# Prologue rebuilt around the turned chunks, maxima with a lead of two, expert tiles written out

## The chip, the cores and the metric

One core of a Trainium2 chip runs the kernel. The metric is the device time of one execution in microseconds (us), lower is better; a kernel's time is the median of its runs.

## The reference

x is 32 sequences of 256 tokens of width 128. Each token is normalised, and three terms are added to x: windowed attention (16 heads of 8, each query sees itself and the 31 keys before it), a shared gated layer, and one of 16 experts, the one with the largest router logit.

```
xn = layernorm(x)
attn: Q, K, V = xn @ Wq.T + bq, ...;  scores = Q K^T / sqrt(8), -inf outside (col <= row) & (row - col < 32)
      softmax(scores) @ V -> @ Wo.T + bo
ffn:  logits = xn @ w_router.T; top 1 of 16; masked = sigmoid(logit) * xn for that expert
      expert = (up * silu(gate)) @ down_proj[e];  shared = silu(xn @ w_gate.T) * (xn @ w_up.T) @ w_down.T
out = x + attn + shared + expert
```

All of it is computed in fp32 or in sums of bf16 parts that come to the same.

## The kernel before

Each engine has its own instruction stream, written out by hand, and the streams meet at semaphores. The tokens are worked in 16 chunks of 512, which are also the 16 pairs of sequences ("batches" 2i and 2i + 1).

**Prologue.** For chunk c SyncE loads x. VectorE takes the moments (`take_stats`), GpSimd the reciprocal deviation `rstd` (a power, `rstd_done`), VectorE normalises (`norm`, L1016). TensorE turns the chunk into a bank (`turn_chunk`, L733), ScalarE copies it to `chunkT` and stores it to `xnT_keep` in memory (`take_xnT`, L584 and L587). TensorE computes 16 logits a token (`route_chunk`, L741), ScalarE copies them (`take_logits`, L592). After chunk 11 VectorE fills all four buffers `stack` with the mask's rows (`mask_stack`, L1043). Queries and keys of pair 0 are projected from chunks loaded back from memory (`project`, L762); ScalarE writes each once in bf16 and once in fp32 (`take_qk`, L617 and L618), and VectorE splits them into three bf16 parts (`split`). SyncE moves the parts into a `stack` by six transfers a batch (`stack_parts`, L403). `take_qk` of pair 1 overwrites `parts` and so waits for `stack_loaded` of batches 0 and 1.

**Scores twice.** `first_scores(n, unit)` (L789) computes 64 columns a query block from `stack[n % 4]` in four units, two banks taking turns. VectorE takes the negated maxima (`take_first`, L1161), splits them (`split_max`), TensorE turns them (`turn_max`), ScalarE copies them to `maxT` (`take_max`, L624), and SyncE writes them into three rows of the stack (`stack_max`, L408). Then `second_scores` (L802) yields score minus maximum, ScalarE takes the exponential (L650), and `add_values` (L823) multiplies with V.

**Loop.** Batch n has 16 items j. At odd j up to 7 the first scores of batch n + 1 are computed; at j = 10 its maxima are turned. The other work (q, k, v, gate, up, turning back, the sum) shares two banks in the order of `shared_bank_order`. `over_pairs` writes out pairs 0, 1, 14, 15 and loops six times over two pairs. SyncE's queue in one pair: `load_xnT(i+2)` (L391), `stack_max(2i+1)`, `stack_parts(2i+4)`, `stack_max(2i+2)`, `stack_parts(2i+5)`, `store_rest(i-1)`. `stack_parts(n)` waits until batch n - 4 has had its second scores. GpSimd scatters the rows by expert into `sorted_keep` during the loop and adds the bias.

**Experts.** 80 tiles of 128 sorted rows. SyncE loads tile s into a ring of 8 (`load_row`, L461) once the send of tile s - 8 has landed (`y_sent`). TensorE turns it (L944), multiplies with the expert's weights (L967), whose number it reads into a register (`load_expert_of`), turns the product (L950) and multiplies again (L957); ScalarE and VectorE stand between. GpSimd adds the tile to `out` by an indirect transfer (`send_back`, L557) from a ring of 4 results. `over_sorted` writes out the first 8 and the last 8 tiles and loops eight times over 8. After the loop over batches, GpSimd waits for all stores of `out` before its first send.

Of the kernel before, what the change touches and what calls it, by code (L numbers as in the profile page):

```python
# [32 lines left out]
P = 128  # L33
# [5 lines left out]
SLOTS = 4  # L39
# [5 lines left out]
SORTED = TILES + EXPERTS  # L45
EPS = 1e-5
# [13 lines left out]
NORM_BEFORE = 12  # L60
# [8 lines left out]
UNITS = 4  # L69

# [21 lines left out]
def shared_uses_after(n, j):  # L92
# [17 lines left out]
def shared_bank_order():  # L110

    order = [("q", 0, 0), ("k", 0, 0), ("q", 1, 0), ("k", 1, 0), *FIRST_USES, ("max", 0, 0)]
# [54 lines left out]
def build(nc, x, wq, bq, wk, bk, wv, bv, wo, bo, wr, wgu, wdn, wg, wu, wd, cst, mask_q, mask_k, tok, out):  # L167
    ctx = ExitStack()
    with ctx:
# [54 lines left out]
        mean, rstd = sb("mean", [P, TILES]), sb("rstd", [P, TILES])  # L224
# [27 lines left out]
        late, late2 = (stack[b][:, :, :, :].rearrange("p h c n -> p (h c n)").bitcast(F32) for b in range(2))  # L252
        ring = late[:, 0:8 * ROW].rearrange("p (r c) -> p r c", c=ROW)
# [5 lines left out]
        e_y = late[:, 3500:3500 + 4 * D].rearrange("p (r c) -> p r c", c=D)  # L259

        chunkT = [dn_sb[:, b * PAIR:(b + 1) * PAIR] for b in range(2)]


        bank = [ctx.enter_context(nc.psum_tensor(f"bank{b}", [P, 512], F32)) for b in range(8)]
        first_bank, second_bank, att_bank, shared_bank = bank[0:2], bank[2:4], bank[4:6], bank[6:8]

# [7 lines left out]
        xn_done, xn_turned, xnT_done = sem("xn_done"), sem("xn_turned"), sem("xnT_done")  # L274
        xnT_stored = [sem(f"xnT_stored{b}") for b in range(2)]
# [17 lines left out]
        row_loaded = [sem(f"row_loaded{r}") for r in range(8)]  # L293
# [3 lines left out]
        y_sent = [sem(f"y_sent{r}") for r in range(4)]  # L297
# [49 lines left out]
        def over_sorted(eng, emit):  # L347

            for s in range(8):
                emit(s, None)  # L350
            with eng.Fori(0, SORTED // 8 - 2) as turn:
                for s in range(8, 16):
                    emit(s, turn * 8)
            for s in range(SORTED - 8, SORTED):
                emit(s, None)
# [5 lines left out]
        def plus(value, ahead, factor=1):  # L361
            return value if ahead is None else value + (ahead if factor == 1 else ahead * factor)

        def wait_count(eng, s, value, ahead):
            if ahead is not None or value > 0:
                eng.wait_ge(s, plus(value, ahead))
# [3 lines left out]
        def _(sp):  # L370
            def load_x(c, b, runtime):
                to = x_res[:, bass.ds(c * PT, PT), :] if runtime else x_res[:, c * PT:c * PT + PT, :]
                src = x_by_chunk[bass.ds(c, 1), :, :, :].rearrange("a p k d -> (a p) k d") if runtime else x_by_chunk[c]
                sp.dma_start(to, src).then_inc(x_loaded[b], 16)


            for c in range(4):
                load_x(c, c, False)
            with sp.Fori(1, PAIRS // 4) as k:
                for b in range(4):  # L380
                    sp.wait_ge(x_loaded[b], k * 16)
                    pass_wait(sp)
                    load_x(k * 4 + b, b, True)
# [9 lines left out]
            def stack_parts(n, step):  # L393
# [7 lines left out]
                for row, q_part, k_part in zip(PART_ROWS, Q_PARTS, K_PARTS):  # L401
                    both = parts[:, q_part:3 + k_part + 1:3 + k_part - q_part, half:half + SEQ]
# [21 lines left out]
            for n in range(2):  # L424
                sp.wait_ge(stacks_masked, n + 1)
                stack_parts(n, plain)
            for b in range(2):
                sp.wait_ge(xnT_stored[b], 16 * (PAIRS // 2))
            sp.wait_ge(stacks_masked, SLOTS)
            for n in range(2, SLOTS):  # L430
                stack_parts(n, plain)
            stack_max(0, plain)

            def pair(i, step):
                if i + 2 < PAIRS:
# [4 lines left out]
                if i + 1 < PAIRS:  # L440
                    stack_max(2 * i + 2, step)
# [882 lines left out]
```

## Time and profile before

| | us |
|---|---|
| median of 3 runs | 785.89 (781.77 to 788.15) |
| profiled execution | 781.12, its span 779.3 |
| TensorE busy, matmul | 634.6 |
| VectorE busy | 415.0 |
| ScalarE busy | 365.4 |
| GpSimd busy | 307.7 |
| mean granted clock of TensorE | 0.936 |

The span runs from the first to the last instruction. Busy times lie beside each other, so they don't add up to the span. A matmul's end is modelled, so TensorE is not at its peak where it counts as busy. PE is TensorE's matmul, PEld its weight load, DVE VectorE, ACT ScalarE, POOL GpSimd, SP SyncE; a q behind the name is the engine's sequencer.

### The profile page before, as it was taken

Reading aid. Unit: us, or ns where it says so; the run is one execution under the profiler, and the core shown is the slowest. Engines: PE = TensorE matmul, PEld = TensorE weight load, DVE = VectorE, ACT = ScalarE, POOL = GpSimd, SP = SyncE. Lnnn points to the kernel's source line nnn. Section 1 sums busy time; section 2 is a strip of 40 time slices with the busy share of each in tenths; the row PEclk is TensorE's granted clock in tenths of the full one; section 3 lists DMA queues with packets and bytes.
Section 4 is the critical chain, followed back from the end, with each engine's and each line's share of the span. In section 5 each row is a group of like instructions: output and inputs, shape, how many; then the busy total and the mean of one; then the engine's idle time right before and its main releaser. Section 6 shows DMA issues by size and latency. Waiting matters only on the chain.

```text
span 779.3 us, 25892 instructions
## 1 busy us (share of the span) xinstructions
PE 634.6 (81%) x9044; PEld 412.5 (53%) x9045; DVE 415.0 (53%) x1064; ACT 365.4 (47%) x978; POOL 307.7 (39%) x335
## 2 busy tenths in 40 slices
PE   4956238798888988887988989898998889898893
PEld 3944125455545646555664665564664555555552
DVE  7981429686443644544645555465451555554552
ACT  2322016466444554554555546555664444444441
POOL 4751000107741450632523304213310677777775
PEclk9995659999989989998999999999999999999998
DMA  9414269424744445354364353354311344444440
GB/s 277 174 56 95 34 123 204 117 52 105 161 100 93 95 116 106 85 126 89 98 124 94 72 109 64 75 89 84 74 29 39 55 60 63 60 60 62 60 60 5
DMA packets 113439, 70.99 MB, mean 91 GB/s; under 512 B 9728, under 2 KB 106624, under 8 KB 113344
## 3 DMA queue, kind: packets, MB, share of 16 engines
q1 hardware_dynamic: 82512, 43.69, 27.6%
q0 software_dynamic: 15696, 15.10, 11.0%
q10 hardware_dynamic: 15136, 10.78, 5.4%
q8 instruction: 78, 1.28, 0.7%
q14 instruction: 17, 0.14, 0.1%
HBM read 21.26 MB, written 23.36 MB: 57 GB/s over the span
## 4 chain that ended last, share of the span: by engine, by line
PE 40%; DMA 12%; issue 10%; DVE 7%; SPq 4%; ACT 2%; POOL 1%; POOLq 0%; DVEq 0%; ACTq 0%
PE bank L802 7%; PE bank L823 6%; DMA xnT<-xnT_keep 5%; PE bank L967 5%; PE bank L775 5%; DMA out<-stack 3%; SPq L403 3%; PE bank L789 3%; PE bank L853 3%; DMA stack<-sorted_keep 2%; PE bank L762 2%; PE bank L957 2%; DVE neg_max L1161 2%; PE bank L850 2%; PE bank L768 1%
## 5 line engine op out<-in xcount | busy, mean ns | idle before, releaser
L650 ACT ACTIVATE probs<-bank 128x320 f32<-128x320 f32 (+1 forms) x512 | 194.3, 411 | 188.2 <-PE bank L802 185.7
L802 PE MATMUL bank<-stack 123*128 123x160 bf16 (+1 forms) x1024 | 136.6, 234 | 49.6 <-DMA stack<-maxT 29.5
L526 POOL TENSOR_TENSOR x_res<-x_res,bo_sb 128x512 f32<-128x512 f32 x16 | 21.2, 1327 | 346.7 <-DVE x_res L1192 346.7
L802 PEld LDWEIGHTS bank<-stack 123*128 123x128 bf16 x1024 | 78.5, 100 | 144.2 <-issue 62.5
L1161 DVE TENSOR_REDUCE neg_max<-bank 128x8 f32<-128x512 f32 x128 | 88.1, 689 | 112.5 <-PE bank L789 110.1
L557 POOL DMA_INDIRECT out<-stack x80 | 124.3, 1554 | 43.3 <-issue 31.3
L823 PE MATMUL bank<-probs,v_sb 128*18 128x160 f32 (+1 forms) x2048 | 116.2, 299 | 0.1
L967 PE MATMUL bank<-gu_sb,stack 128*128 x160 | 85.0, 614 | 0.3 <-ACT stack L699 0.2
L518 POOL DMA_INDIRECT sorted_keep<-send,slot x64 | 67.7, 1057 | 27.9 <-issue 14.6
L1250 DVE SCALAR_TENSOR_TENSOR stack<-stack,bank 128x256 f32<-128x256 f32 x80 | 33.7, 422 | 76.7 <-ACT stack L707 74.1
L789 PE MATMUL bank<-stack 120*32 120x64 bf16 x4096 | 62.1, 198 | 4.3 <-issue 4.3
L789 PEld LDWEIGHTS bank<-stack 120*32 120x32 bf16 x4096 | 58.9, 99 | 11.7 <-issue 7.6
L707 ACT ACTIVATE stack<-bank 128x256 f32<-128x256 f32 x80 | 30.7, 384 | 52.2 <-PE bank L967 52.2
L823 PEld LDWEIGHTS bank<-probs,v_sb 128*18 128x18 f32 x2048 | 34.9, 97 | 32.0 <-issue 3.5
L957 PE MATMUL bank<-dn_sb,stack 128*128 x320 | 51.6, 284 | 0.1
L950 PEld LDWEIGHTS bank<-cst_sb,stack 128*128 128x128 f32 x160 | 18.9, 140 | 59.3 <-issue 30.0
L1037 DVE TENSOR_TENSOR q<-q,parts 128x512 f32<-128x512 f32 x16 | 11.1, 694 | 60.3 <-ACT q L618 60.3
L1199 DVE SCALAR_TENSOR_TENSOR gated<-th,bank 128x512 f32<-128x512 f32 x32 | 21.8, 682 | 39.8 <-ACT th L642 36.0
L957 PEld LDWEIGHTS bank<-dn_sb,stack 128*128 128x128 f32 x320 | 41.8, 190 | 1.7 <-issue 0.3
L853 PE MATMUL bank<-wd_sb,hT 128*128 128x128 f32 x256 | 39.9, 280 | 0.0
L950 PE MATMUL bank<-cst_sb,stack 128*128 128x128 f32 x160 | 31.5, 279 | 9.6 <-issue 8.6
L775 PE MATMUL bank<-xnT,wg_sb 128*128 128x512 f32 x64 | 36.0, 645 | 1.9 <-DVE x_res L1192 1.4
(119 smaller groups left out, 1003.3 us busy)
## 6 DMA issues: line engine op xcount, KB each, us to landing
stack<-parts SPq DMA_DIRECT2D x192, 128.0 KB
sorted_keep<-blank ACTq DMA_DIRECT2D x10, 528.0 KB, 6.6
stack<-sorted_keep SPq DMA_DIRECT2D x80, 66.0 KB, 2.0
x_res<-in_x SPq DMA_DIRECT2D x16, 256.0 KB, 4.8
xnT_keep<-dn_sb ACTq DMA_DIRECT2D x16, 256.0 KB, 3.8
xnT<-xnT_keep SPq DMA_DIRECT2D x16, 256.0 KB, 6.4
gu_sb<-in_wgu POOLq DMA_DIRECT2D x16, 256.0 KB
out<-x_res SPq DMA_DIRECT2D x15, 256.0 KB
```

The source lines that it names most:

```text
L518: nc.gpsimd.indirect_dma_start(sorted_dram, bass.IndirectOffsetOnAxis(slot[:, t:t + 1].bitcast(U32), 0), send[:, b, k, :], None, bounds_ch ...
L557: nc.gpsimd.indirect_dma_start(out, bass.IndirectOffsetOnAxis(ring[:, s % 8, D:D + 1].bitcast(U32), 0), e_y[:, s % 4, :], None, bounds_che ...
L650: act.activation(probs[:, j % 4, :, 0:width], second_bank[j % 2][:, :].rearrange("p (u w) -> p u w", u=2)[:, :, 0:width], ACT.Exp).then_in ...
L775: nc.tensor.matmul(shared_bank[b][:, :], w[:, f * P:(f + 1) * P], xnT[i % 2][:, :], start=True, stop=True).then_inc(shared_out[b], 1)
L789: last = nc.tensor.matmul(first_bank[unit % 2][blk * WINDOW:(blk + 1) * WINDOW, k * BAND:(k + 1) * BAND], stack[n % SLOTS][0:ROWS_Q, h, 0, ...
L802: last = nc.tensor.matmul(second_bank[j % 2][:, u * 256:u * 256 + width], stack[n % SLOTS][0:ROWS_K, h, 1, k0:k0 + P], stack[n % SLOTS][0: ...
L823: last = nc.tensor.matmul(att_bank[n % 2][row:row + 2 * (DH + 1), col:col + width], values[:, place * (DH + 1):(place + 2) * (DH + 1)], pr ...
L853: last = nc.tensor.matmul(into, hT[:, i % 2, f, at:at + P], wd_sb[:, f * D:(f + 1) * D], start=False, stop=(f == 1))
L950: last = nc.tensor.transpose(att_bank[s % 2][:, f * P:(f + 1) * P], e_h[:, s % 2, f * P:(f + 1) * P], ident)
L957: last = nc.tensor.matmul(shared_bank[s % 2][:, 0:D], e_hT[:, s % 2, f * P:(f + 1) * P], dn_sb[:, bass.ds(experts[s] * (2 * D) + f * D, D) ...
L967: nc.tensor.matmul(first_bank[s % 2][:, :], rowT[:, s % 2, :], gu_sb[:, bass.ds(experts[s] * (2 * F), 2 * F)], start=True, stop=True).then ...
L1161: nc.vector.tensor_reduce(neg_max[:, n % 2, side, GROUPS * half:GROUPS * (half + 1)], first_bank[unit % 2][:, :].rearrange("p (h w) -> p h ...
```

## The change

**Prologue.** ScalarE normalises, as `x * rstd + shift` with two pointer operands; GpSimd makes `shift = -mean * rstd` in one more operation. Pairs 0 and 1 are projected from `chunkT` while it is there (`project_first`, after chunks 1 and 2). Pair 0's parts have a buffer of their own, so `take_qk` waits for the stacks only from pair 2 on. VectorE masks stacks 0 and 1 after chunk 3's moments and 2 and 3 after chunk 11's, and splits pairs 0 and 1 after chunks 5 and 9. TensorE computes the first scores of batches 0 and 1 behind chunks 13 and 15. The chunk loops are written out.

**Maxima.** First scores and maxima run for batch n + 2 instead of n + 1; SyncE's queue has a new order.

**Experts.** All 80 tiles are written out. The ring has 16 rows (in stack 2, so the loads wait for batch 30's second scores, not 29's), the results 8. One read of an expert number a tile, without bounds check.

```diff
+RING = 16
-NORM_BEFORE = 12
+MASKS_AT, FIRST_SPLIT_AT, SECOND_SPLIT_AT, REST_MASKS_AT = 3, 5, 9, 11
+FIRST_AT, SECOND_AT = 13, 15
+MAX_LEAD = 2
...
-        of = n + 1 if POST[j] == "max" else n - 1
+        of = n + MAX_LEAD if POST[j] == "max" else n - 1
...
         @block.sync
...
-            for n in range(2):
-                sp.wait_ge(stacks_masked, n + 1)
-                stack_parts(n, plain)
+            sp.wait_ge(stacks_masked, 2)
+            stack_parts(0, plain)
+            stack_parts(1, plain)
+            sp.wait_ge(stacks_masked, SLOTS)
+            stack_parts(2, plain)
+            stack_max(0, plain)
             for b in range(2):
                 sp.wait_ge(xnT_stored[b], 16 * (PAIRS // 2))
-            sp.wait_ge(stacks_masked, SLOTS)
-            for n in range(2, SLOTS):
-                stack_parts(n, plain)
-            stack_max(0, plain)
+            stack_max(1, plain)
             def pair(i, step):
                 if i + 2 < PAIRS:
                     load_xnT(i + 2, step)
-                stack_max(2 * i + 1, step)
+                if i + 1 < PAIRS:
+                    stack_parts(2 * i + 3, step)
+                    stack_max(2 * i + 2, step)
                 if i + 2 < PAIRS:
                     stack_parts(2 * i + 4, step)
-                if i + 1 < PAIRS:
-                    stack_max(2 * i + 2, step)
-                if i + 2 < PAIRS:
-                    stack_parts(2 * i + 5, step)
                 if i >= 1:
                     store_rest(i - 1, step)
+                if i + 1 < PAIRS:
+                    stack_max(2 * i + 3, step)
...
         @block.gpsimd
...
-                nc.gpsimd.tensor_copy(mean[:, t], moments[:, c % 4, :, 0])
-                nc.gpsimd.tensor_tensor(rstd[:, t], var_eps[:, :], neg_half[:, :], ALU.pow).then_inc(rstd_done, 1)
+                nc.gpsimd.tensor_scalar(neg_mean[:, t], moments[:, c % 4, :, 0], -1.0, 0.0, ALU.mult, ALU.add)
+                own.link(nc.gpsimd.tensor_tensor(rstd[:, t], var_eps[:, :], neg_half[:, :], ALU.pow))
+                nc.gpsimd.tensor_tensor(shift[:, t], neg_mean[:, t], rstd[:, t], ALU.mult).then_inc(rstd_done, 1)
...
         @block.scalar
...
+            def norm(c):
+                act.wait_ge(rstd_done, c + 1)
+                if c >= 2:
+                    act.wait_ge(xn_turned, c - 1)
+                for k in range(PT):
+                    t = c * PT + k
+                    last = act.activation(xn[c % 2][:, k, :], x_res[:, t, :], ACT.Identity, bias=shift[:, t:t + 1], scale=rstd[:, t:t + 1])
+                last.then_inc(xn_done, 1)
...
-                    if i >= 1:
+                    if i >= 2:
                         for n in (2 * i - 2, 2 * i - 1):
                             step.wait(act, stack_loaded[n % SLOTS], 96 * (n // SLOTS + 1), 48)
...
+            for c in range(PAIRS):
+                norm(c)
+                if c >= 1:
+                    take_xnT(c - 1)
+                if c >= 2:
+                    take_logits(c - 2)
+                if c in (3, 7):
+                    for what in "qk":
+                        take_qk(what, (3, 7).index(c), plain)
+                if c == FIRST_AT + 1:
+                    take_max(0, plain)
+            take_xnT(PAIRS - 1)
+            take_logits(PAIRS - 2)
+            take_max(1, plain)
+            take_logits(PAIRS - 1)
...
         @block.tensor
...
+            for c in range(PAIRS):
+                turn_chunk(c)
+                if c >= 1:
+                    route_chunk(c - 1)
+                if c == 1:
+                    pe.wait_ge(weights_loaded, 16 * 12)
+                    pe.wait_ge(prepared, 1)
+                if c in (1, 2):
+                    for what in "qk":
+                        project_first(what, c - 1)
+                if c in (FIRST_AT, SECOND_AT):
+                    n = (FIRST_AT, SECOND_AT).index(c)
+                    for unit in range(UNITS):
+                        first_scores(n, unit, plain)
+                    turn_max(n, plain)
+            route_chunk(PAIRS - 1)
+            for b in range(2):
+                pe.wait_ge(xnT_loaded[b], 16)
+            for use in FIRST_USES:
+                shared_use(*use, plain)
+            pe.wait_ge(att_cleared, 1)
...
         @block.vector
...
+            for c in range(PAIRS):
+                take_stats(c)
+                if c == 2:
+                    dve.wait_ge(weights_loaded, 16 * 12)
...
+                if c == MASKS_AT:
+                    dve.wait_ge(masks_loaded, 32)
+                    mask_stack(0)
+                    mask_stack(1)
+                if c == FIRST_SPLIT_AT:
+                    split(0, plain)
+                if c == SECOND_SPLIT_AT:
+                    split(1, plain)
+                if c == REST_MASKS_AT:
+                    mask_stack(2)
+                    mask_stack(3)
+            for n in range(2):
+                for unit in range(UNITS):
+                    take_first(n, unit, plain)
+                split_max(n, plain)
...
+            def load_row(s):
+                if s >= RING:
+                    sp.wait_ge(y_sent[s % 8], 16 * ((s - RING) // 8 + 1))
+                sp.dma_start(ring[:, s % RING, :], by_tile[s]).then_inc(row_loaded[s % RING], 16)
```

## Rows read from the trace of the kernel before

**Rows 1.** Windows: length, busy us of PE, PEld, DVE, ACT, POOL (instructions), clock, DMA, GB/s
```profile
0.00:68.00 68.00, 45.70 (x208) 40.16 (x213) 50.70 (x208) 16.70 (x37) 35.62 (x62) 0.91 0.58 166
68.00:85.50 17.50, 8.94 (x145) 5.01 (x144) 6.87 (x15) 3.62 (x6) 0.00 (x0) 0.78 0.14 26
85.50:109.50 24.00, 0.27 (x2) 0.13 (x2) 3.63 (x7) 0.38 (x1) 0.00 (x0) 0.51 0.48 78
109.50:594.90 485.40, 426.41 (x7960) 274.25 (x7960) 267.27 (x591) 266.83 (x692) 145.60 (x191) 0.95 0.46 99
```

**Rows 2.** Timeline, 73 to 110 us: start, length, instruction [idle before and releaser]
```profile
73.31 0.69 ACT L617 ACTIVATE parts<-bank,bqs 128x512 bf16<-128x512 f32 x1 [8.64 <-DMA stack<-parts]
...
84.14 0.68 DVE L1161 TENSOR_REDUCE neg_max<-bank 128x8 f32<-128x512 f32 x1
...
89.48 6.21 SPq L403 DMA_DIRECT2D stack<-parts  x8
...
109.53 0.71 PE L802 MATMUL bank<-stack 123*128 123x160 bf16 x4 [23.40 <-DMA stack<-maxT]
```

**Rows 3.** Waits of TensorE from 109.6 to 594.9 us: total, times, longest
```profile
PE bank L802 <- DMA stack<-maxT: 29.5, 7, 23.4
...
PE bank L762 <- DMA xnT<-xnT_keep: 12.6, 6, 3.2
```

**Rows 4.** Timeline, the expert tiles: GpSimd's first and last send, two tiles on TensorE
```profile
608.90 1.59 POOL L557 DMA_INDIRECT out<-stack  x1 [2.93 <-DMA out<-x_res]
...
691.05 1.02 PE L967 MATMUL bank<-gu_sb,stack 128*128 x2
...
692.68 1.02 PE L967 MATMUL bank<-gu_sb,stack 128*128 x2
...
772.03 1.55 POOL L557 DMA_INDIRECT out<-stack  x1 [0.30 <-issue]
```

**Rows 5.** Chain that ended last, 690 to 712 us: start, length, what
```profile
692.84 2.90 DMA out<-stack
...
695.98 2.53 DMA stack<-sorted_keep
```

**Rows 6.** Timeline of ScalarE in the prologue
```profile
8.81 1.28 ACT L584 ACT_TABLE_LOAD   x1 [8.81 <-issue]
...
49.72 0.69 ACT L617 ACTIVATE parts<-bank,bqs 128x512 bf16<-128x512 f32 x1 [1.56 <-PE bank L762]
50.31 0.68 ACT L618 ACTIVATE q<-bank,bqs 128x512 f32<-128x512 f32 x1
...
52.59 0.60 ACT L584 ACTIVATE dn_sb<-bank 128x512 f32<-128x512 f32 x1
...
53.62 0.22 ACT L592 ACTIVATE gu_sb<-bank 128x64 f32<-128x64 f32 x1 [0.43 <-ACT dn_sb L584]
```

**Rows 7.** Groups by form, 600 to 779 us: busy, mean ns | idle before, releasers
```profile
L699 ACT ACTIVATE stack<-bank 128x128 f32<-128x128 f32 x80 | 22.1, 278 | 29.4 <-PE bank L944 25.8
```

**Rows 8.** Timeline of TensorE, the turning of two chunks in a row
```profile
29.74 1.09 PE L733 MATMUL bank<-cst_sb,gu_sb 128*128 128x128 f32 x4
...
32.19 1.09 PE L733 MATMUL bank<-cst_sb,gu_sb 128*128 128x128 f32 x4
```

**Rows 9.** Timeline of VectorE and GpSimd, 14 to 46 us
```profile
14.20 0.22 DVE L1025 CAST ident_bf<-cst_sb 128x128 bf16<-128x128 f32 x1
...
33.49 9.35 POOL L486 TENSOR_TENSOR rstd<-var_eps,neg_half 128x4 f32<-128x4 f32 x1
33.91 8.89 DVE L1043 COPY stack<-mask_sb 128x8192 bf16<-128x8192 bf16 x4
42.72 0.86 DVE L1000 BATCH_NORM_STATS2 stats<-x_res 128x6 f32<-128x128 f32 x4
...
44.19 0.20 POOL L484 TENSOR_SCALAR var_eps<-moments 128x4 f32<-128x4 f32 x1 [1.35 <-DVE moments L1005]
...
44.60 1.11 POOL L486 TENSOR_TENSOR rstd<-var_eps,neg_half 128x4 f32<-128x4 f32 x1
```

More of the change, by code:

```diff
@@ L223, in build @@
         neg_half = sb("neg_half", [P, PT])
-        mean, rstd = sb("mean", [P, TILES]), sb("rstd", [P, TILES])
+        neg_mean, rstd, shift = (sb(n, [P, TILES]) for n in ("neg_mean", "rstd", "shift"))
         slot = sb("slot", [P, TILES], I32)
@@ L345, in over_pairs, with over_sorted, wait_count, load_x @@
                 emit(i, Step())
[L347 to L355, printed above, removed]
+        def over_sorted(emit):
+            for s in range(SORTED):
+                emit(s)
         def pass_wait(eng):
             eng.sem_inc(waits_passed, 1)
[L361 to L366, printed above, removed]
+        def wait_count(eng, s, value):
+            if value > 0:
+                eng.wait_ge(s, value)
         @block.sync
         def _(sp):
[L371 to L383, printed above, removed]
+            def load_x(c):
+                if c >= 4:
+                    sp.wait_ge(x_loaded[c % 4], c // 4 * 16)
+                sp.dma_start(x_res[:, c * PT:c * PT + PT, :], x_by_chunk[c]).then_inc(x_loaded[c % 4], 16)
+            for c in range(PAIRS):
+                load_x(c)
             def load_xnT(i, step):
@@ L401, in stack_parts @@
                 for row, q_part, k_part in zip(PART_ROWS, Q_PARTS, K_PARTS):
-                    both = parts[:, q_part:3 + k_part + 1:3 + k_part - q_part, half:half + SEQ]
+                    both = parts_of(n // 2 if step.ahead is None else 1)[:, q_part:3 + k_part + 1:3 + k_part - q_part, half:half + SEQ]
                     sp.dma_start(stack[n % SLOTS][row, :, :, :].rearrange("p h c n -> p (h c n)"), both).then_inc(stack_loaded[n % SLOTS], 16)
@@ L594, in _ @@
[L594 to L605 removed]
+                act.activation(logits[:, c * PT:c * PT + PT, :], logit_bank[c % 2][:, 0:PT * E].rearrange("p (t e) -> p t e", e=E),
+                               ACT.Copy).then_inc(logits_done, 1)
@@ L927, in _, with load_expert, expert_tile @@
             experts = {}
[L929 to L944 removed]
+            def load_expert(s):
+                _, got = nc.values_load_multi_w_load_instructions(
+                    expert_of[0:1, s:s + 1], engines=[pe.engine], min_val=0, max_val=EXPERTS - 1,
+                    skip_runtime_bounds_check_because="a count of at most EXPERTS marks, cut to EXPERTS - 1 where it was made")
+                experts[s] = got[0]
+            def expert_tile(s):
+                def turn_row(s):
+                    pe.wait_ge(row_loaded[s % RING], 16 * (s // RING + 1))
+                    wait_count(pe, rowT_done, s - 1)
+                    nc.tensor.transpose(second_bank[s % 2][:, 0:P], ring[:, s % RING, 0:D], ident).then_inc(row_turned, 1)
                 def turn_h(s):
[L947 to L948 removed]
+                    wait_count(pe, h_done, s + 1)
+                    wait_count(pe, e_hT_done, s - 1)
                     for f in range(2):
@@ L959, in down @@
                     last.then_inc(y_out, 1)
-                if s == 0 and ahead is None:
+                if s == 0:
+                    load_expert(0)
                     turn_row(0)
@@ L1031, in _ @@
             plain = Step()
             def split(i, step):
+                parts = parts_of(i if step.ahead is None else 1)
                 for k, full in enumerate((q32, k32)):
```

270 lines of the change are left out of this document (91 added, 179 removed).

## The prediction, on record before the changed kernel was run

> **What bounds the kernel now.** I read the table of windows first, then the waits of TensorE, then the timeline of the first 110 us, and last the chain of waits through the expert tiles. Four stretches follow from them. The normalising of the sixteen chunks fills the first 68 us, the first scores and the first values the next 17.5 [rows 1]. Then TensorE stands still: twelve transfers of parts are issued from 89.48 us on, the maxima's transfer stands behind them, and TensorE waits 23.4 us for it, up to 109.53 [rows 2]. Batch 0 starts only there. The loop over the 32 batches takes 485.4 us, 15.2 each, with TensorE busy for 426.4 [rows 1]. Beside the 23.4 us it waited there 29.5 - 23.4 = 6.1 us for maxima and 12.6 for turned chunks [rows 3]. From the first send of an expert tile to the last, 608.90 to 772.03 us, 79 tiles take 163.1 us, 2.07 each [rows 4]. TensorE alone repeats a tile in 692.68 - 691.05 = 1.63 us, and GpSimd, whose send takes 1.55 after a gap of 0.30, in 1.86 [rows 4]. Neither is reached. The chain shows why: it goes through a send's landing and then through the load that waited for it [rows 5], since with eight rows in the ring a row can only be loaded once the send of eight tiles before has landed. So the reader sees three losses: a stall before batch 0, small stalls in the loop, and a ring that is too short at the end.
>
> **Part 1, the prologue.** The normalising leaves VectorE for ScalarE. What does ScalarE pay? An Identity of 512 columns with one pointer operand takes 0.69 us, a Copy of the same shape 0.60 [rows 6], so a pointer operand costs 0.09. A Copy of 128 columns takes 0.278 [rows 7]. With two pointers that is 0.45, and as two activations in a row start 0.59 apart where one takes 0.69 [rows 6], each after the first costs 0.35: 4 x 0.35 + 0.1 = 1.5 us for a chunk. Its source is SBUF where the rows read PSUM; I add nothing and keep 4 x 0.45 = 1.8 as the upper bound, 4 x 0.28 = 1.1 as the lower. The copy of the turned chunk, its store and the copy of the logits span 52.59 to 53.84, 1.25 us [rows 6], with gaps 1.45. So ScalarE needs 2.95 us a chunk, and TensorE, which repeats a chunk in 32.19 - 29.74 = 2.45 [rows 8], is no longer the pace. The Trainium skill ("ScalarE: Activation LUTs", section "What ACT_TABLE_LOAD costs") gives 186 ns + 0.833 ns a column, 93 ns more for each pointer operand and 93 ns of overlap, an estimate of 1.64 us a chunk; by it batch 0 would start some 2 us later than by my rows.
>
> Two stalls come on top, both from the masks. The four mask copies take 8.89 us on VectorE, and GpSimd's power for the deviation, 1.11 us elsewhere, ran 9.35 us and ended with them [rows 9]. The change puts two copies (4.4 us) behind chunk 3's moments and two behind chunk 11's. VectorE can't start chunk 3 before the weights, at 14.4 us [rows 9]; its moments are there at 15.9 (1.47 from the statistics' start to GpSimd's, 42.72 to 44.19 [rows 9]), the copies end at 20.3, and GpSimd's four operations (1.52 us for the present three [rows 9], 1.8 with the shift) end at 21.6. ScalarE, free at 17.4, waits some 4 us. The second pair of copies, near 46.4 to 50.9, holds chunk 10's power in the same way: 3 us. The Trainium skill ("SBUF — State Buffer", section "SBUF: two separate sides") says that the one of the two engines that starts first keeps the shared ports for its whole instruction. The row differs, for the power had started 0.42 us ahead of the copies and was held all the same; by the page the second stall would fall away and the time be 3 us less.
>
> The schedule by ScalarE: table loaded at 10.1 us [rows 6], chunks 0 to 2 to 17.4, chunk 3 from 21.6; the four activations of pair 0's q and k add 2.5 (0.59 each), so chunk 4 comes at 27. At 2.95 each chunk 7 is at 36, with pair 1's q and k chunk 8 at 42, chunk 10 due at 48 and held to 51, chunk 13 at 60. Then TensorE does the first scores of batch 0: a reduction of 0.68 [rows 2] for each of four units behind one another, the split and the turning, 4.6 us from 64.4 to 69, and chunks 14 and 15 stand behind them. The second set ends at 79.2, chunk 15's logits at 81. The first values and gates follow; in the stretch from 68 to 85.5 us TensorE was busy 8.94 us with these and three units of scores [rows 1], so 6 us for them alone. Batch 0 starts at 87, against 109.5: **22.5 us less**.
>
> Why does the stall of 23.4 us not come back? The parts of batches 0 and 1 now lie in a buffer of their own, so q and k of pair 1 need not wait for them (that wait was 8.64 us [rows 2]). Twelve transfers of parts and the maxima took 20 us from 89.48 [rows 2], so six take 10. Those of batches 0 and 1, split behind pair 0's q and k (ready at 27), run from 30 to 50 us, those of batch 2 from 51 to 61, all under the chunks, and the maxima's are issued at 69 with an empty queue. Only batch 3's parts are issued after 87. Without the cover of the chunks these 30 us would stand in front of batch 0. Bounds: 80 us with neither mask stall, 95 with activations at 1.8 and both first-score sets delayed by a colder clock.
>
> **Part 2, the loop.** The maxima of batch n + 2 are made in batch n, so they land a whole batch early: 6.1 us of waits go. The load of a turned chunk now stands ahead of the parts on SyncE's queue instead of behind a set of them: 12.6 us of waits lose their cause, but they partly cover other things (ScalarE, the ring of banks), so I take 9. One of 31 sets of first scores moves ahead of the loop, 2 us. The clock of TensorE was at 0.51 of full speed before batch 0 (the granted clock, its lower level of 1.2 GHz) [rows 1]; a busy TensorE enters the loop warm, 2 us. Against it stands a new need: first scores now want their parts a batch earlier. For an even batch the parts are issued after their split on VectorE, by my estimate 2 us into the batch before, so 13 of 15.2 us before they are needed, and land in 10. In batch 0 the parts of batch 3 stand behind a chunk's load and beside the blank rows, and ScalarE's next q waits for them: 2 us lost. In all 6.1 + 9 + 2 + 2 - 2 = **17 us less**, between 7 and 26. Waits on SyncE's queue: the store of a finished pair now stands ahead of an odd batch's maxima, which have a batch to spare.
>
> **Part 3, the experts.** The ring grows to 16 rows and 8 results, and the loop with its seven jumps back goes. A row's way around is then at most half of what the ring allows, and the slowest engine is the pace: GpSimd, 79 x 1.86 = 146.9 us instead of 163.1, **16.2 us less**. TensorE's 1.63 us includes one read of an expert number, as after the change, and hides under GpSimd. The row loads start one batch later, 15 us before use, at 2.53 each [rows 5]: nothing. The 14 us from the loop's end to the first send are untouched. Bounds: 10 to 17.
>
> **The sum** is 22.5 + 17 + 16.2 = 55.7 us. The profiled execution took 781.1 us (span 779.3 and 1.8 around it), 4.8 below the median of the runs, 785.9. From the median, 785.9 - 55.7 gives **730 us**.
>
> **The rivals.** (a) The prologue gains only half: ScalarE's chain, not the parts, is then the new wait, with 1.8 us a normalising and longer stalls behind the masks, batch 0 at 97: 740 us. For it speaks that three engines now hand one chunk around in order; against it that VectorE runs ahead. (b) The experts don't get faster: their pace is set elsewhere (the landing of a send, 2.90 us [rows 5], or code that must be fetched in one stream), and 2.07 us a tile stay: 746 us. Against it speaks that the last send already starts 0.30 us behind the one before it [rows 4]. (c) More than forecast: no mask stalls, and the loop gives back all its waits (26 us): 714 us. (d) Slower than before: the parts of even batches land late. TensorE then stands in front of the first scores in each of 14 even batches, with exponentials and values queued behind. To eat 55.7 us each wait must be 4.0 us, the landing 13 + 4 = 17 us after the issue where the rows say 10. It decides from there.
>
> **How the numbers follow.** Forecast 0.62, (a) 0.14, (b) 0.08, (c) 0.12, (d) 0.02, and 0.02 that several parts fail and about nothing is left. Holding (a), (b) and most of (c) with the bounds of the prologue and the loop gives 712 to 752. A change within 1% (8 us) is what a measurement of this kernel can't tell from none: faster 0.96, same 0.02, slower 0.02.
>
> **What would show it.** Batch 0's second scores starting near 87 us; ScalarE's normalising at 0.35 us apiece; a hole of 3 to 5 us in ScalarE at 17 us and near 48; no wait for turned chunks or maxima in the loop, which takes 468 us; sends 1.86 us apart throughout. Wrong would be a first wait for parts in the waits of TensorE, or sends further apart than 1.9.

## The result and the profile after

The changed kernel takes 749.94 us (median of 4 runs, 746.27 to 751.04) against 783.83 for the kernel before in the same measurement: a ratio of 0.9554, 95% interval 0.9495 to 0.9612. Forecast were 730 us. The time is inside the range of 712 to 752, near its upper end, and 20 us above the forecast. Two of the three terms came out within about a microsecond; the third, the loop, missed by 23 us and went the other way. That the sum stayed inside its range is luck: the upper end was set to hold rivals (a) and (b), and neither of them came about.

The windows of the changed kernel, with the columns of [rows 1]: the prologue in three pieces, the loop over the batches, and the expert tiles from the first send to the last.

```profile
0.00:36.00 36.00, 19.69 (x78) 14.67 (x79) 20.14 (x92) 18.89 (x45) 18.67 (x45) 0.95 0.76 213
36.00:68.00 32.00, 22.85 (x219) 20.78 (x219) 17.50 (x61) 20.57 (x52) 17.91 (x33) 0.50 0.52 135
68.00:88.10 20.10, 17.10 (x180) 12.73 (x181) 7.26 (x20) 5.24 (x13) 0.00 (x0) 0.54 0.09 30
88.10:579.80 491.70, 423.24 (x7831) 272.71 (x7829) 265.77 (x585) 266.54 (x692) 148.29 (x191) 0.94 0.47 101
594.10:741.10 147.00, 130.30 (x692) 81.78 (x690) 80.95 (x233) 73.01 (x228) 122.92 (x79) 0.96 0.47 60
```

The loop is longer than in [rows 1] (491.70 us to 485.40) although TensorE is busy 3.2 us less in it. So something new keeps TensorE waiting. The waits of TensorE in the loop (total, times, longest), as in [rows 3], show what:

```profile
PE bank L790 <- issue: 32.4, 5, 7.8
PE bank L790 <- ACT probs L640: 16.2, 16, 4.7
```

The two rows of [rows 3] are gone: no wait for maxima, none for turned chunks. In their place stand 32.4 us of "issue" (TensorE waits for nothing that the profile shows) in five pieces, and exponentials that are late by up to 4.7 us. The kernel before had the same "issue" row at its second scores, with half the time, in the same list of waits as [rows 3]; the prediction has no term for it:

```profile
PE bank L802 <- issue: 15.3, 5, 3.4
PE bank L802 <- ACT probs L650: 3.9, 14, 0.4
```

Five is the number of times that the loop of pairs jumps back. The chain of waits of the changed kernel has these pieces (start, length):

```profile
217.37 5.73 issue
280.63 6.11 issue
343.30 7.50 issue
409.35 6.10 issue
473.10 5.54 issue
```

and that of the kernel before, at the same point of its turns, half of that:

```profile
236.87 3.13 issue
301.37 2.57 issue
363.97 2.89 issue
426.32 2.84 issue
488.17 2.50 issue
```

During the longest piece of the changed kernel, 343.0 to 350.8 us, the table of DMA queues has this row (packets, MB, share) for the queue that brings instructions:

```profile
q8 instruction: 2, 0.03, 1.9%
```

and from 363.7 to 366.9 us in the kernel before this one:

```profile
q8 instruction: 1, 0.02, 2.4%
```

Each packet holds 16,384 bytes. In the records of the changed kernel the two start at 343.27 and 347.76 us: 4.5 us apart, and TensorE goes on 3 us behind the second. In the kernel before, one starts at 363.81 in the stall, and the next (368.49) when TensorE is at work again. Why two? Either the code behind the loop's top crosses the end of a packet sooner than before (**alignment**), or the fetch is slow because of what SyncE issues just then (**contention**). Six transfers of parts start at the jump in both kernels (363.40 us before, 343.36 after); new is the chunk load ahead of them (342.64). The experiments separate the two.

The late exponentials come from ScalarE. Its own waits in the loop, in the changed kernel:

```profile
ACT probs L640 <- PE bank L790: 175.1, 223, 8.1
...
ACT parts L607 <- DMA stack<-parts: 15.0, 6, 5.7
```

The last row is new in the loop. At item 12 of an even batch ScalarE takes q of pair i+2 into the single `parts` buffer, and must wait until the transfers of the pair before have landed. The exponentials stand behind it on ScalarE, the second scores behind these.

### The profile page after: what moved, and what is told of

It is laid out like the page before. It is cut to its first block, busy times and chain, and to the rows that moved or that the text cites. A ratio compares the mean times of both kernels' runs of the same rounds, so it can differ in the third digit from the quotient of the medians.

```text
span 748.4 us, 24847 instructions
## 1 busy us (share of the span) xinstructions
PE 624.5 (83%) x9044; PEld 410.1 (55%) x9044; DVE 395.9 (53%) x1000; ACT 388.8 (52%) x1042; POOL 311.4 (42%) x351
## 4 chain that ended last, share of the span: by engine, by line
PE 48%; issue 9%; DMA 9%; DVE 5%; POOL 3%; ACT 2%; SPq 2%; POOLq 0%; ACTq 0%; DVEq 0%
PE bank L811 8%; PE bank L790 8%; PE bank L763 7%; PE bank L959 6%; DMA stack<-parts 4%; DMA out<-stack 4%; PE bank L841 3%; PE bank L777 3%; PE bank L948 3%; POOL out L550 3%; SPq L398 2%; PE bank L838 2%; PE bank L756 2%; PE bank L941 1%; DVE neg_max L1117 1%
## 5 line engine op out<-in xcount | busy, mean ns | idle before, releaser
L790 PE MATMUL bank<-stack 123*128 123x160 bf16 (+1 forms) x1024 | 137.0, 234 | 49.8 <-issue 32.4
L959 PE MATMUL bank<-gu_sb,stack 128*128 x160 | 82.8, 600 | 0.2 <-ACT stack L696 0.2
L1227 DVE SCALAR_TENSOR_TENSOR stack<-stack,bank 128x256 f32<-128x256 f32 x80 | 33.4, 418 | 32.4 <-ACT stack L704 32.3
L948 PE MATMUL bank<-dn_sb,stack 128*128 x320 | 50.1, 279 | 0.1
L763 PE MATMUL bank<-xnT,wg_sb 128*128 128x512 f32 x64 | 38.1, 680 | 1.4 <-DVE x_res L1148 1.4
L763 PE MATMUL bank<-xnT,wu_sb 128*128 128x512 f32 x64 | 38.1, 678 | 0.0
```

What stands on the lines that cost most here:

```text
L763: nc.tensor.matmul(shared_bank[b][:, :], w[:, f * P:(f + 1) * P], xnT[i % 2][:, :], start=True, stop=True).then_inc(shared_out[b], 1)
L790: last = nc.tensor.matmul(second_bank[j % 2][:, u * 256:u * 256 + width], stack[n % SLOTS][0:ROWS_K, h, 1, k0:k0 + P], stack[n % SLOTS][0: ...
L948: last = nc.tensor.matmul(shared_bank[s % 2][:, 0:D], e_hT[:, s % 2, f * P:(f + 1) * P], dn_sb[:, bass.ds(experts[s] * (2 * D) + f * D, D) ...
L959: nc.tensor.matmul(first_bank[s % 2][:, :], rowT[:, s % 2, :], gu_sb[:, bass.ds(experts[s] * (2 * F), 2 * F)], start=True, stop=True).then ...
L1227: nc.vector.scalar_tensor_tensor(e_gated[:, s % 2, :], e_th[:, s % 2, :], 1.0, first_bank[s % 2][:, 0:F], ALU.add, ALU.mult).then_inc(e_ga ...
```

## The experiments

All times below stand against runs of the kernel before on the same chip. In four such measurements its median was 783.83, 782.28, 778.62 and 781.58 us, and most variants were run only twice. So a few us between two medians decide nothing, and small effects are read from rows of the one profiled execution of each kernel, and are as sure as one execution is. "The loop" is from batch 0's first second scores to the end of the last batch's copy of `att`: 486.0 us before (109.53 to 595.52), 492.3 after the change (88.12 to 580.39).

**1. TensorE's program moved by 128 instructions, all in one place.**

```diff
+            for _ in range(128):
+                pe.sem_inc(waits_passed, 1)
             pe.wait_ge(const_loaded, 32)
```

> The changed kernel with 128 empty instructions (an increment of a semaphore that nobody waits for) ahead of TensorE's first wait, where TensorE is idle until 12 us; nothing else. It moves TensorE's whole program by 128 instructions against the 16,384-byte packets by which its instructions are fetched. Theory (alignment: the top of the loop of pairs lies so near the end of a packet that each jump back needs two packets one after the other): the five stalls ahead of the first second scores of a turn fall from 5.5 to 7.5 us to about 2.5 to 3.1, as in the kernel before, with one packet inside each; the time falls by about 17 us, to 733. Rival (the fetch is slow because the chunk load and six parts transfers are now issued at the same moment): stalls and time stay as they are, 750 within 3.

Measured: 738.53 us (ratio 0.9459, 0.9338 to 0.958). The stalls at the jumps fell as expected, here in the waits of TensorE and the chain of waits:

```profile
PE bank L792 <- issue: 16.3, 6, 3.3
...
226.68 2.52 issue
...
347.94 2.63 issue
```

The loop took 474.7 us, 17.6 less. But the time fell by only 11: the 128 increments were not free. TensorE's first transpose came at 20.52 instead of 12.03 us, and batch 0 at 95.05. A later start also moves everything against everything else, so the next run does the same without that.

**2. The same 128 instructions, sixteen ahead of each of chunks 4 to 11.**

```diff
             for c in range(PAIRS):
+                if 4 <= c < 12:
+                    for _ in range(16):
+                        pass_wait(pe)
                 turn_chunk(c)
```

> The changed kernel with the 128 empty instructions of TensorE spread as 16 ahead of each of the chunks 4 to 11, where TensorE has idle time, instead of all ahead of its first wait (which started its first transpose at 20.52 instead of 12.03 us). Theory (alignment of the loop's top with the 16,384-byte packets): the five stalls at the jump back stay at about 3 us as with the first padding, and the start of batch 0 comes back from 95.05 to 88 to 92 us: the time 732 to 737. Rival (the stalls fell because of the later start of batch 0, which moved the transfers against the fetch): they are 5.5 to 7.5 us again, the time about 750.

Measured: 734.34 us (0.9419, 0.9319 to 0.9519); span 729.7 against 748.4. Batch 0 starts at 88.12 us, exactly where it starts in the changed kernel, so all 18.6 us are the loop's (473.7 us). The medians differ by 15.6 us. Waits of TensorE in the loop:

```profile
PE bank L790 <- issue: 16.5, 6, 3.3
PE bank L790 <- ACT probs L640: 15.3, 15, 5.0
...
PE bank L777 <- issue: 5.6, 4, 2.8
```

The stall halves, and a small part (5.6 us) comes up again at first scores a few us further on, where the second packet is now needed. The number of instruction packets in the whole execution fell by five, one for each jump back. Changed kernel, then this one:

```profile
q8 instruction: 89, 1.46, 0.8%
q8 instruction: 84, 1.38, 0.8%
```

But for these instructions, which have slack where they stand, nothing was changed, and SyncE issues the chunk load and the six transfers at the jump as before (333.87 and 334.58 us at the third one). Alignment holds.

**3. The chunk load moved away from the jump.**

```diff
             def pair(i, step):
-                if i + 2 < PAIRS:
-                    load_xnT(i + 2, step)
                 if i + 1 < PAIRS:
                     stack_parts(2 * i + 3, step)
                     stack_max(2 * i + 2, step)
+                if i + 2 < PAIRS:
+                    load_xnT(i + 2, step)
```

> The changed kernel with SyncE's chunk load put behind the six transfers of stack 2i+3 and the maxima's transfer, no longer at the top of the turn. Rival to alignment (the chunk load at the top of the turn competes with the instruction fetch): the five stalls at the jump back fall from 5.5 to 7.5 us to about 3. Theory (alignment): they stay, as TensorE's program is the same to the instruction. The load then starts some 6 us later, still ahead of the projection at item 12 of the next even batch: no wait for it, time 748 to 752.

Measured: 805.7 us (1.0334, 1.0179 to 1.0489), slower than before the change. On the question it answers clearly: TensorE's waits for "issue" at the second scores stayed, though the load is 17 us away from the jump (issued at 319.26, the jump's stall at 302.06). Contention of the chunk load is refuted:

```profile
PE bank L750 <- DMA xnT<-xnT_keep: 52.6, 14, 4.8
PE bank L790 <- issue: 33.5, 5, 9.5
```

My expectation of the time was badly wrong. The load stands behind the transfer of the maxima of batch 2i+2, and with a lead of two these are only made at item 10 of batch 2i, two items ahead of the projection that needs the chunk. The loop took 549.8 us (90.63 to 640.47). With a lead of two the load has to stand ahead of these maxima, and the place that the change gives it is a necessary part of it. Further back, behind the parts of batch 2i+4, it could not stand at all: these parts are made from that very chunk, and the streams would wait for each other without end.

**4. Two buffers of parts.**

```diff
+        parts_even = dn_sb[:, 5 * PAIR:8 * PAIR].bitcast(BF16).rearrange("p (a n) -> p a n", a=6)
         def parts_of(i):
-            return parts_first if i == 0 else parts
+            return parts_first if i == 0 else (parts_even, parts)[i % 2]
...
-                    if i >= 2:
-                        for n in (2 * i - 2, 2 * i - 1):
+                    if i >= 3:
+                        for n in (2 * i - 4, 2 * i - 3):
```

A second buffer of its own does not fit into SBUF, so it takes the room of the down weights of experts 10 to 15, and these are loaded behind the transfers of pair 14.

> The changed kernel with two buffers of parts, one for even and one for odd pairs (the one for even pairs lies in the room of the down weights of experts 10 to 15, which are loaded behind pair 14 instead of in pairs 6 to 9), so that ScalarE's q of pair i waits for the transfers of pair i-2 and not of pair i-1. Theory (ScalarE's q at item 12 waits 15.0 us in six batches for parts to land, and holds the exponentials, hence TensorE's second scores): those 15 us go; as far as nothing else is late there the time falls by 10 to 15 us, to 735 to 740. Rival (that wait only shows a general lag of the transfers): the wait moves to TensorE's first scores, which then wait for the stacks, and the time falls by less than 4 us.

Measured: 743.09 us (0.9531, 0.9479 to 0.9583), span 741.4: 7 us less than the changed kernel, between the two expectations. Of these 5.1 lie in the loop, which took 487.2 us; of the rest, 1.5 lie between the loop and the first send. ScalarE no longer waits for parts in the loop; TensorE's waits there:

```profile
PE bank L801 <- ACT probs L651: 5.2, 16, 1.4
...
PE bank L788 <- DMA stack<-dn_sb: 3.8, 2, 2.0
```

Late exponentials cost 11 us less (16.2 to 5.2), and 3.8 us come back as first scores that wait for the stack. The stalls at the jumps hold 34.0 us, 1.6 more. So the parts wait was real, and about half of the exponentials' 11 us only stood in front of other waits.

**5. VectorE's mask copies into its idle stretches.** Stacks 0 and 1 are masked ahead of the wait for the weights, stacks 2 and 3 ahead of the split of pair 1.

```diff
                 if c == 2:
+                    dve.wait_ge(masks_loaded, 32)
+                    mask_stack(0)
+                    mask_stack(1)
                     dve.wait_ge(weights_loaded, 16 * 12)
...
                 if c == SECOND_SPLIT_AT:
+                    mask_stack(2)
+                    mask_stack(3)
                     split(1, plain)
```

> The changed kernel with VectorE's four mask copies moved into VectorE's two idle stretches: stacks 0 and 1 ahead of its wait for the weights (idle 9.1 to 14.0 us), stacks 2 and 3 ahead of the split of pair 1 (idle 33.5 to 40.8 us). Theory (ScalarE waits 4.04 us ahead of chunk 3's and 4.08 us ahead of chunk 10's normalising because GpSimd's small operations beside a mask copy take over 2 us each): a copy in an idle stretch delays only GpSimd operations with slack, so both holes shrink, batch 0 starts 4 to 8 us earlier (80 to 84 instead of 88.12), the time falls by as much. Rival (the holes come from the late statistics of the chunk behind the copies or from the load of x): the first hole stays, as the copies still precede statistics 3, and the gain is at most 4 us.

Measured: 742.92 us (0.9515, 0.9396 to 0.9634), span 741.1. In the changed kernel ScalarE waited for GpSimd's shift 4.04 us ahead of chunk 3 and 4.08 ahead of chunk 10. Now it waits 1.95 us ahead of chunk 1, not at all ahead of chunk 3, and 0.29 ahead of chunk 10:

```profile
13.79 1.65 ACT L578 ACTIVATE gu_sb<-x_res,shift,rstd 128x128 f32<-128x128 f32 x4 [1.95 <-POOL shift L480]
...
47.99 1.65 ACT L578 ACTIVATE gu_sb<-x_res,shift,rstd 128x128 f32<-128x128 f32 x4 [0.29 <-POOL shift L480]
```

Batch 0 starts at 84.17 instead of 88.12 us: 4 us of the two holes' 8 reach the loop, the low end of what I expected. Another 2.9 us lie in the loop, which took 489.4; the run doesn't show why, and a difference of that size in one execution may be none.

**6. The pairs written out.** On every engine `over_pairs` emits all 16 pairs one after the other, and nothing jumps back.

```diff
-            for i in (0, 1):
-                emit(i, Step())
-            with eng.Fori(0, 6) as turn:
...
+            for i in range(PAIRS):
+                emit(i, Step())
```

> The changed kernel with all 16 pairs written out on every engine, so that nothing jumps back. Theory (all of the stall at the top of a turn is the fetch behind a jump, 5.5 to 7.5 us five times here and 2.5 to 3.1 in the kernel before): the five stalls go wholly, 30 us less, and so do the empty waits and register arithmetic of a turn; the time is about 720. Rival (a program three times as long is fetched at the rate at which it runs, which holds TensorE somewhere else, as its instruction packets then come in every few us): waits for issue spread over the batches, less than 15 us gained, over 735.

Measured: 705.65 us (0.9051, 0.896 to 0.9142), 44 us faster than the changed kernel and 14 us more than the 30 that I gave for the jumps. The rival (code fetched all the time slows TensorE down) has nothing on its side: in the loop, the waits of TensorE show 0.7 us of "issue" and not the five pieces. The window of its loop (batch 0 starts at 91.19 us), to be held against the fourth one above:

```profile
91.20:533.80 442.60, 410.00 (x7831) 262.98 (x7829) 264.61 (x585) 266.40 (x692) 149.02 (x191) 0.98 0.51 112
```

The same 7831 matmuls, but TensorE is busy 410.00 us instead of 423.24, at a granted clock of 0.98 instead of 0.94. That is the part that I had left out: after a stall TensorE computes for a while at the lower level. In the changed kernel, behind the stall of 343.30, the windows read 0.50 (1.2 GHz) first and full speed only later:

```profile
350.00:352.00 2.00, 1.20 (x24) 0.87 (x27) 0.00 (x0) 0.65 (x2) 0.00 (x0) 0.50 0.61 107
352.00:354.00 2.00, 2.00 (x45) 1.65 (x34) 1.01 (x3) 0.82 (x3) 0.00 (x0) 0.50 0.16 28
...
366.00:390.00 24.00, 23.09 (x484) 15.82 (x483) 15.39 (x35) 14.40 (x39) 8.59 (x10) 1.00 0.53 112
```

The kernel before paid this too, behind its stall of 2.89 us:

```profile
366.90:372.00 5.10, 4.71 (x93) 3.60 (x94) 1.30 (x4) 2.02 (x5) 0.00 (x0) 0.50 0.75 136
```

So of the 49.7 us by which the loop is shorter (492.3 to 442.6), 32.4 are the stalls and 13.2 TensorE's shorter busy time. Batch 0 starts 3 us later here; that doesn't come from the writing out, as experiment 10 starts it where experiment 5 does (83.95 and 84.17 us).

**7. The kernel before, its pairs written out in the same way.**

> The kernel before with its 16 pairs written out, as was done to the changed kernel (whose batches then took 444.5 us instead of 491.9). It takes the jump back out of both kernels, so that what is left of the difference is what the change itself does to the loop. Theory (my loop term of 17 us was right in its own sum, and the two-packet jumps hid it): the stalls of 15.3 us go and with them some 5 us of lowered clock; batches 485.4 to about 465, the time about 760 to 765, and the changed kernel's batches are 17 to 24 us shorter than these. Rival (the lead of two and the earlier chunk load are worth nothing, the parts wait took all of it): the batches here come to 450 or less and the time to 748 or less.

Measured: 762.3 us (0.9787, 0.965 to 0.9924). The loop takes 471.3 us (109.91 to 581.20), 14.7 less than with jumps. Against the changed kernel written out, 442.6, the difference is 28.7 us, more than my 17 and 3 above my bound of 26. The rival, which asked for 450 us or less, falls. The waits of TensorE tell why the kernel before gained so little from losing its jumps:

```profile
PE bank L753 <- DMA xnT<-xnT_keep: 28.6, 12, 3.1
```

Waits for chunks were 12.6 us with jumps [rows 3]. It looks as if the stalls at the jumps had given the chunk loads time to land; without them the same loads are late by 28.6 us. Nor did the clock gain: TensorE is busy 425.20 us at 0.95, as against 426.41 at 0.95 in [rows 1].

**8. The kernel before with the 128 instructions of experiment 1.**

> The kernel before with the 128 empty instructions ahead of TensorE's first wait. Theory (alignment is chance: it can go either way): the five stalls at the jump back, 2.5 to 3.1 us, may stay or rise to 5 to 7; if 3 us is the case of one packet and 6 that of two, nothing in between shows. The start of batch 0 is up to 8 us later where the prologue does not absorb them: 780 to 795 if the stalls stay, 797 to 812 if they rise. Rival (the stall depends on the distance of the jump, not on the place of the loop's top): stalls as they are.

Measured: 798.91 us in a single run, span 797.1. Batch 0 starts 7.6 us later, at 117.09, and the loop takes 497.1 us, 11 more. The stalls at the top stayed, and new ones came behind them. Waits of TensorE in the loop:

```profile
PE bank L804 <- issue: 15.8, 5, 3.3
PE bank L791 <- issue: 14.8, 7, 5.2
```

and the chain of waits at one turn, two stalls with 1.3 us between them:

```profile
241.95 3.07 issue
246.32 2.27 issue
```

The instruction packets of this turn start at 242.39 and 246.28 us: TensorE goes on 2.6 us behind the first, soon runs out of code again, and goes on 2.3 us behind the second. Both expectations missed: neither as before nor 6 us in one piece. The execution fetches 83 instruction packets where the kernel before fetched 78, one more for each jump back. I read the three forms together so: what the stall costs depends on how much work stands between the loop's top and the end of the packet that holds it. With none, TensorE waits once for both packets (5.5 to 7.5 us, the changed kernel); with a little, it waits twice (here); with enough, the second packet comes under the work (2.5 to 3.1 us, the kernel before).

**9. The kernel before, its expert tiles alone written out.** Its own ring of 8 rows and 4 results stays; the number of the expert is read once a tile, as in the changed kernel.

```diff
-            for s in range(8):
-                emit(s, None)
-            with eng.Fori(0, SORTED // 8 - 2) as turn:
-                for s in range(8, 16):
-                    emit(s, turn * 8)
-            for s in range(SORTED - 8, SORTED):
-                emit(s, None)
+            for s in range(SORTED):
+                emit(s, None)
```

> The kernel before with its expert tiles written out on all engines and the expert's number read once per tile, but with its own ring of 8 rows, 4 outputs and waits. Theory (the send on GpSimd at 1.86 us a tile is the floor and the jumps back are what was lost): from the first send to the last 147 to 149 us instead of 163.1, the time 764 to 768 of 780. Rival (the longer rings are what the gain came from): less than 6 us faster.

Measured: 770.42 us (0.9847, 0.9787 to 0.9907). From the first send to the last:

```profile
608.59 1.59 POOL L552 DMA_INDIRECT out<-stack  x1 [2.99 <-DMA out<-x_res]
...
760.89 1.55 POOL L552 DMA_INDIRECT out<-stack  x1 [0.30 <-issue]
```

152.3 us, against 163.1 before [rows 4] and 147.0 in the changed kernel. So 10.8 of the 16.1 us come from the jumps with the reads that went with them, and 5.3 from the longer rings (and the bounds check that is gone there). TensorE still waits 9.7 us for rows here, in 16 pieces, and never in the changed kernel. I had taken the short ring for the main loss; it was the smaller one.

**10. All that helped, together.** The changed kernel with its pairs written out, two buffers of parts and the mask copies moved.

> The changed kernel with all three: pairs written out (44 us less than the changed kernel), two buffers of parts (7 less), VectorE's mask copies in its idle stretches (7 less). If they add, about 692; the parts wait is larger in the written-out kernel (20.1 us on ScalarE against 15.0), so the buffers may be worth more there: 685 to 695. Rival (they overlap, since each shortens the same waits): 697 to 704.

Measured: 688.01 us (4 runs, 685.86 to 691.01; ratio 0.8824, 0.8752 to 0.8897). Its windows, loop and experts:

```profile
84.00:523.10 439.10, 413.17 (x7831) 266.13 (x7829) 265.70 (x585) 265.44 (x692) 147.63 (x191) 0.98 0.52 113
535.30:682.40 147.10, 129.07 (x689) 81.10 (x688) 80.42 (x230) 72.78 (x227) 123.05 (x79) 0.96 0.46 59
```

By the spans of the profiled runs it is 59.2 us shorter than the changed kernel (748.4 to 689.2), where the three alone give 47.1, 7.0 and 7.3, 61.4 in all. As far as single executions can tell, they hardly overlap. In the loop TensorE is now busy 94% of the time; 6.7 us of what is left are first scores that wait for their parts.

## Why the prediction was right, and where it was wrong

**Part 1, the prologue: right.** Batch 0 starts at 88.12 us, forecast 87; the gain is 21.4 us for 22.5. ScalarE's normalising and its holes, from its timeline:

```profile
21.23 1.65 ACT L578 ACTIVATE gu_sb<-x_res,shift,rstd 128x128 f32<-128x128 f32 x4 [4.04 <-POOL shift L480]
...
44.44 1.64 ACT L578 ACTIVATE gu_sb<-x_res,shift,rstd 128x128 f32<-128x128 f32 x4
45.98 0.58 ACT L588 ACTIVATE dn_sb<-bank 128x512 f32<-128x512 f32 x1
...
51.27 1.65 ACT L578 ACTIVATE gu_sb<-x_res,shift,rstd 128x128 f32<-128x128 f32 x4 [4.08 <-POOL shift L480]
```

Four activations take 1.64 to 1.65 us, and the next instruction starts 1.54 behind their start: my 1.5 us, worked out from activations of other shapes, was good to 3%. The Trainium skill ("ScalarE: Activation LUTs", section "What ACT_TABLE_LOAD costs"), whose formula gave 1.64 us, agrees with the length of the group, my sum with the distance of the starts. Holes were forecast as some 4 and 3 us; they are 4.04 and 4.08. The cause is as it was put. GpSimd's operations beside the second pair of mask copies, which run from 46.72 to 51.18:

```profile
46.15 2.87 POOL L479 TENSOR_TENSOR rstd<-var_eps,neg_half 128x4 f32<-128x4 f32 x1
49.10 2.14 POOL L480 TENSOR_TENSOR shift<-neg_mean,rstd 128x4 f32<-128x4 f32 x1
51.40 0.19 POOL L477 TENSOR_SCALAR var_eps<-moments 128x4 f32<-128x4 f32 x1 [0.16 <-POOL shift L480]
```

The shift takes 2.14 us here and 0.20 later. The power had started 0.57 us before the copies, and was held until the first of the two was done. Here the measurement decides against the rule of the Trainium skill ("SBUF — State Buffer", section "SBUF: two separate sides") by which the engine that starts first keeps the ports for its whole instruction: in this case too it was held.

That the term came out so close is in part luck, for two sizes offset each other inside it. A chunk went through ScalarE in 2.65 us, not my 2.95: begun at 44.44, ScalarE would be free for the next at 47.09, had its shift been there. The stretch behind the chunks was slower: the granted clock was 0.50 from 36 to 68 us and 0.54 after. I had allowed for a colder clock only in the bounds.

**Part 3, the experts: the size right, the loss put down to the wrong cause at first.** 147.0 us for 146.9. That they run at the pace of GpSimd's send holds throughout. The opening paragraph of the prediction, though, named only the ring as the loss; experiment 9 gives two thirds of it to the jumps and the reads, which the change took away too.

**Part 2, the loop: wrong, by 23 us.** Forecast was 17 us less, measured 6.3 more. The waits for maxima (6.1) and chunks (I took 9 of 12.6) went in full: both rows of [rows 3] vanished. The step that failed is the sum "6.1 + 9 + 2 + 2 - 2", in three places:

- It has no term for the jump back. I read the stalls at the jump as fixed, without asking what they are made of. They rose from 15.3 to 32.4 us. Experiment 2 takes 18.6 us off the loop by shifting the program alone, so this is the larger piece of the miss, and nothing in what the change means to do has to do with it: it follows from how many instructions now stand ahead of the loop's top on TensorE.
- The "- 2" for ScalarE's wait for parts was too small. I had seen this wait and charged it to batch 0 only. It took 15.0 us in six batches, 12.3 more in late exponentials than before (16.2 to 3.9). By experiment 4 it is worth 5.1 us of the loop.
- "A busy TensorE enters the loop warm, 2 us" came about at the entry only. The first window of the loop in the changed kernel and in the kernel before:

```profile
88.10:92.00 3.90, 3.54 (x130) 2.88 (x129) 3.44 (x8) 2.30 (x6) 0.00 (x0) 1.00 0.71 177
109.50:114.00 4.50, 4.47 (x96) 3.48 (x100) 2.90 (x7) 1.79 (x5) 0.00 (x0) 0.57 0.54 146
```

From 96 to 100 us the clock is back at 0.61, and over the first 52 us of the loop both kernels stand at 0.90. Over the whole loop it is 0.94 to the 0.95 of [rows 1].

Rest of the account: with experiment 2 the loop is 12.3 us shorter than before, with the jumps taken out of both kernels 28.7. So the change does shorten the loop; of its size no single number can be given, as one comparison lies below my 17 and the other above my bound of 26. Rival (d), parts of even batches late, named the right transfers but the wrong waiter: it is ScalarE's q that waits for them, not TensorE's first scores, and its price stayed far from deciding the sign. Rivals (a), (b) and (c) fell with the measured prologue, experts and loop.

## What to carry to other kernels

Look at "issue" waits that come once a turn: they are fetches of code behind a jump back, here they cost from 2.5 to 7.5 us a turn by the place of the loop's top, and an edit far ahead of the loop doubled them. So compare two versions of a looped kernel with the code shifted or the loop written out before judging an edit inside it, and count, with each stall, the stretch of lowered clock behind it. When a wait is removed, list who next waits for the same transfers, on every engine and not only on the one that was late.

## What the runs showed of the hardware that I had not expected

- The second packet of instructions behind a jump starts 3.3 to 4.5 us behind the first in the changed kernel, where TensorE stands still (217.24 and 220.56, 280.56 and 284.38, 343.27 and 347.76 us), and 3.2 to 4.7 in the kernel before, where it is at work again (488.08 and 491.32, 363.81 and 368.49). So the gap is not made by the standing. TensorE goes on 2.3 to 3.0 us behind the start of the packet that it needs, in both. The packets themselves took 0.9 to 1.4 us. What fills the time between them stays open. Only one shift, of 128 instructions, was tried on each kernel, so the stall as a function of the place is not mapped.
- Straight-line code was fetched without a stall at TensorE: over 442.60 us of batches written out, 0.7 us of "issue" is left, and in the 147.0 us of written-out expert tiles none.
- TensorE's clock stood at 0.50 for the 32 us from 36 us on while TensorE was busy 22.85 us of them. In the kernel before it was busy 45.70 us of the first 68 at 0.91 [rows 1].
- Increments of a semaphore on TensorE are not free: 128 of them put its first transpose back from 12.03 to 20.52 us in the changed kernel, and from 9.13 to 20.52 in the kernel before. Spread over eight chunks, where TensorE had slack, they did not move the start of batch 0 (88.12 us).
